# Transposes of two masks together, and small TensorE groups moved beside them

### What is the reference?

```python
# graph layer: x is (8192, 128), adj is (8192, 8192) int32
h = h_in @ W_att
e = h @ a_att[:F_] + (h @ a_att[F_:]).T
att = jnp.where(adj > 0, e, MASK_FILL)
att = jax.nn.softmax(att, axis=1)
h_prime = att @ h
emb = jax.nn.elu(h_prime)
...
# FFN layer, on the layernorm of x + the graph layer's result
sw = jax.nn.softmax((xm @ W_slice.T + b_slice) / temp, axis=-1)
st = jnp.einsum('bhnc,bhng->bhgc', fx, sw) / (snorm + 1e-05)[..., None]
...
out = jnp.einsum('bhgc,bhng->bhnc', ot, sw).transpose(0, 2, 1, 3).reshape(B, N, D_INNER)
return out @ out_w.T + out_b
```

### What was edited?

On TensorE, in every step but the first, the transposes of two masks are issued together at each fourth group, instead of one mask's at each second. The aggregate goes from group 6 to 4, the second split slices from 6 to 8, the transposes of x1n from 9 to 8, the logits from 17 and 23 to 16 and 20, with the maxima, exponentials, sums and weights that follow them on the other engines. VectorE makes each mask one earlier in its order (MLEAD 9 for 7, MHEAD 5 for 4).

```diff
-MLEAD = 7
-MHEAD = 4
+MLEAD = 9
+MHEAD = 5
...
-LOGITS = (17, 23)
-MAXIMA = (20, 26)
-EXPS = (22, 28)
-SUMS = (24, 30)
-WEIGHTS = (24, 30)
+LOGITS = (16, 20)
+MAXIMA = (19, 23)
+EXPS = (22, 26)
+SUMS = (24, 28)
+WEIGHTS = (24, 28)
...
-SPLIT_SLICES = (0, 6)
+SPLIT_SLICES = (0, 8)
...
             def first(e, n):
-                if n == 6:
+                if n == 4:
                     aggregate(e)
 
             def second(e, n, sums, general=False):
-                if n == 9:
+                if n == 8:
                     turn_x1n(e)
...
                 def stream(s, behind, final):
                     for n in range(NG):
-                        if n % GPM == 0:
-                            m = n // GPM + AHEAD
-                            if m < NM:
-                                transposes(s, m)
-                            elif not final:
-                                transposes(s + 1, m - NM)
+                        together = 2 if behind else 1
+                        if n % (together * GPM) == 0:
+                            for m in range(n // GPM + AHEAD, n // GPM + AHEAD + together):
+                                if m < NM:
+                                    transposes(s, m)
+                                elif not final:
+                                    transposes(s + 1, m - NM)
```

### Where does the old version spend its time?

The page is one execution under the profiler, slowest core; times in us unless marked ns, Lnnn a source line. Parts: engine busy times, 40 slices in busy tenths (PEclk is TensorE's granted clock), DMA queues, the critical chain, the costliest instruction groups (busy, mean ns, idle before and its releaser), DMA issues.

```text
span 933.9 us, 18732 instructions
## 1 busy us (share of the span) xinstructions
PE 888.3 (95%) x6013; PEld 714.4 (76%) x6013; DVE 759.1 (81%) x1466; ACT 692.3 (74%) x1157; POOL 280.4 (30%) x209
## 2 busy tenths in 40 slices
PE   6759999999999999999999999999999998789998
PEld 6637677777777777777777777777777776569998
DVE  5989556898989898989898899999998988754334
ACT  4348588979797979797978888888879794633331
POOL 0054013233333333343334242434243435300000
PEclk9869999999999999999999999999999998899999
DMA  6948999999999999999999999999999984126862
GB/s 204 362 188 334 395 357 400 409 395 410 412 410 412 409 413 409 412 410 412 410 412 409 413 410 411 412 411 411 411 412 410 412 300 161 56 95 252 308 207 91
DMA packets 92748, 326.08 MB, mean 349 GB/s; under 512 B 7816, under 2 KB 13320, under 8 KB 88864
## 3 DMA queue, kind: packets, MB, share of 16 engines
q1 hardware_dynamic: 85936, 301.41, 82.5%
q10 hardware_dynamic: 6768, 24.12, 6.4%
HBM read 301.39 MB, written 24.12 MB: 349 GB/s over the span
## 4 chain that ended last, share of the span: by engine, by line
PE 87%; DVE 7%; ACT 3%; issue 1%; DMA 1%; POOL 1%; SPq 0%; DVEq 0%; POOLq 0%; ACTq 0%
PE acc L1155 50%; PE pair L1155 14%; PE tp L1238 12%; PE pST L1155 5%; PE tp L1572 2%; ACT adjT L1002 1%; DVE vst L1614 1%; PE tp L1306 1%; PE tp L1155 1%; DVE xst L1608 1%; DMA xs<-in_x_dram 1%; PE pair L1269 1%; DVE mask L1655 0%; PE tp L1163 0%; ACT yy L930 0%
## 5 line engine op out<-in xcount | busy, mean ns | idle before, releaser
L1002 ACT ACTIVATE adjT<-tp 128x1024 fp32r<-128x1024 uint8 x512 | 493.7, 1035 | 53.2 <-PE acc L1155 46.3
L1155 PE MATMUL acc<-adjT,ghi 128*128 128x512 f32 x1024 | 425.3, 415 | 5.6 <-ACT adjT L1002 3.0
L1155 PE MATMUL acc<-adjT,glo 128*128 128x512 f32 x1024 | 403.3, 394 | 0.0
L1655 DVE TENSOR_SCALAR mask<-adj 128x2048 uint8<-128x2048 int32 x256 | 328.1, 1306 | 14.8 <-PE tp L1238 12.9
L1155 PEld LDWEIGHTS acc<-adjT,ghi 128*128 128x128 f32 x1024 | 193.8, 189 | 41.2 <-issue 3.5
L1155 PEld LDWEIGHTS acc<-adjT,glo 128*128 128x128 f32 x1024 | 194.2, 190 | 33.6
L1238 PEld LDWEIGHTS tp<-identb,mask 128*128 128x128 bf16 x2048 | 117.0, 99 | 71.1 <-issue 58.7
L1238 PE MATMUL tp<-identb,mask 128*128 128x128 bf16 x2048 | 160.7, 222 | 2.1 <-DVE flag L1745 2.1
L757 POOL TENSOR_TENSOR sw<-es,r 128x1024 f32<-128x1024 f32 x29 | 77.2, 2664 | 80.0 <-DVE r L1908 78.7
L717 POOL TENSOR_TENSOR c<-c,expo 128x8 f32<-128x8 f32 x16 | 36.4, 2278 | 118.5 <-ACT yy L930 118.5
L712 POOL TENSOR_TENSOR c<-c,expo 128x8 f32<-128x8 f32 x16 | 29.1, 1816 | 101.8 <-ACT c L920 98.9
(11 more groups left out here) (376 smaller groups left out, 1127.8 us busy)
## 6 DMA issues: line engine op xcount, KB each, us to landing
adj<-in_adj_dram SPq DMA_DIRECT2D x128, 2048.0 KB, 12.0
slice_weights_scratch<-sw ACTq DMA_DIRECT2D x15, 1024.0 KB, 8.0
swl<-slice_weights_scratch SPq DMA_DIRECT2D x9, 1024.0 KB, 7.1
inT<-slice_weights_scratch SPq DMA_DIRECT2D x6, 1024.0 KB, 6.9
xs<-in_x_dram SPq DMA_DIRECT2D x16, 256.0 KB, 6.6
xin<-in_x_dram ACTq DMA_DIRECT2D x16, 256.0 KB, 7.1
x_scratch<-x ACTq DMA_DIRECT2D x16, 256.0 KB, 6.4
out_dram<-lg SPq DMA_DIRECT2D x16, 256.0 KB, 2.6
```

The costliest lines, as they stand in the source:

```text
L1002: act.activation(adjT[:, n % NAT, :], tp8[m % NTP][:, n % GPM, :], ACT.Copy, bias=-FLOOR)\
L1155: return pe.matmul(out_ap, lhsT, rhs, start=start, stop=stop)
L1655: ts(mask[:, h % NMB, :, :], adjb[q % NBUF].rearrange("p (a h j) -> p a h j", a=TA, h=MPQ)[:, :, h % MPQ, :], 0, FLOOR, ALU.is_gt, ALU.add ...
```

### How long did it take before?

| what | value |
|---|---|
| median of 3 runs | 934.65 us |
| the profiled execution | 935.67 us, span 933.9 us |
| TensorE busy | 888.3 us (95%) |
| TensorE weight loads | 714.4 us (76%) |
| VectorE busy | 759.1 us (81%) |
| ScalarE busy | 692.3 us (74%) |
| GpSimd busy | 280.4 us (30%) |
| DMA | 326.08 MB, mean 349 GB/s |
| chain that ended last | PE 87%, DVE 7%, ACT 3% |

### What was predicted before the run?

The prediction took TensorE to bound the kernel where the change acts. Eight fewer returns to wide products at 0.08 us, 0.65 us a step, made 9.7 us over 15 steps; it forecast 925.5 us, range 921.5 to 931.0.

### What happened to the run time?

Run time went up by 6.2%.

| | before | after |
|---|---|---|
| median (6 runs each) | 934.58 us | 991.12 us |
| ratio, 95% interval | | 1.0617 [1.0593, 1.0641] |
| profiled execution, span | 935.67 us, 933.9 us | 990.73 us, 989.0 us |
| TensorE busy | 888.3 us | 903.3 us |
| VectorE, ScalarE busy | 759.1, 692.3 us | 731.6, 692.5 us |

A forecast was written before the change was run, and what follows sets the result against it.

The forecast's parts named there:

- TensorE bounds the kernel: Middle of the kernel: TensorE busy all 41.00 us of 41 at full clock, so instructions taken off it shorten the span.
- way back: On TensorE, first wide product after transposes takes 0.32 us, usually 0.23; eight fewer a step save 0.65 us, 9.7 in all.
- the logits' move: On TensorE, moving the logits' products was said to save nothing itself, as they are wide too.
- some slack: ScalarE (34.78 of 41 us busy) and VectorE (37.17) were said to have some, though ScalarE loses its lead behind the aggregate.
- counter-case: ScalarE or VectorE falls behind at the denser stretches; each of 15 steps loses 1 us, giving about 940 us with the gain.

### Why was the prediction wrong?

**What decided the time.** The kernel went from 934.6 to 991.1 us because the second half's softmax work was moved up. `es`, the buffer of exponentials, is one buffer for both halves of a step (only the last two steps have a second one). Between writing its first and its second content lie the first half's sums on VectorE and its weights on GpSimd. Before, those sums (place 24) stood ahead of the second maxima (26); the change put the second maxima at 23, ahead of them. So the first sums wait for another reduction and subtraction of 2.46 us, GpSimd starts that much later, and the chain from the first exponential to the free buffer takes 484.90 - 478.04 = 6.9 us where ScalarE has only four evictions, 3.7 us, to do. ScalarE stands in its program order for 3.2 us, its evictions stand behind it, and TensorE stands still for 3.2 us in each of thirteen steps. Turning the two round on VectorE, with all else of the change kept, gave 934.5 us; putting the whole softmax chain (logits, maxima, exponentials, sums and weights) back to its old places, with the pairs kept, gave 927.3 us; the moved chain alone in the kernel before gave 986.25 us.

**The prediction began from this: TensorE bounds the kernel, so what leaves it is time off the span.** Right for the kernel before, where TensorE was busy for all 41.00 us of a stretch of 41. It says nothing of work that is only moved, and that is where the loss came from.

**It then summed the gain: 0.08 us is lost at each way back from short instructions to the wide products, and pairs save eight of them a step, 9.7 us in all.** The mechanism was right, and the size a step nearly. With the old softmax places and fewer bytes of the adjacency loaded, a step takes 43.98 us, where the kernel before takes 44.69: 0.71 us, against 0.65 forecast. The count was short by one: a step of the kernel before has 18 ways back in its trace, a step with pairs 9, so nine are gone, and 9 x 0.08 is 0.72. What was missed is that the transfers allow hardly a shorter step. With the pairs, the old softmax places and all bytes the first full steps take 43.97 us; VectorE begins to wait for the adjacency in them, and most steps from 368 us on take about 44.8 us. This kernel gained 6.0 us; with a seventeenth of a step's bytes left out the gain was 12.0 us, against a kernel before of 932.93 us. This is VectorE's timeline of the kernel with the pairs, the old softmax places and all bytes, whose mean-and-variance rows (`mv`) come once a step:

```profile
242.30 0.38 DVE L1864 BATCH_NORM_AGGREGATE mv<-bst 128x2 f32<-128x6 f32 x4 [0.16 <-DVE bst L1860]
286.27 0.38 DVE L1864 BATCH_NORM_AGGREGATE mv<-bst 128x2 f32<-128x6 f32 x4 [0.16 <-DVE bst L1860]
293.11 1.23 DVE L1656 TENSOR_SCALAR mask<-adj 128x2048 uint8<-128x2048 int32 x1 [0.58 <-DMA adj<-in_adj_dram]
...
598.01 0.38 DVE L1864 BATCH_NORM_AGGREGATE mv<-bst 128x2 f32<-128x6 f32 x4 [0.16 <-DVE bst L1860]
642.81 0.38 DVE L1864 BATCH_NORM_AGGREGATE mv<-bst 128x2 f32<-128x6 f32 x4 [0.16 <-DVE bst L1860]
```

**Of the logits' move it said that it saves nothing itself.** True, and this is the step that failed: the move was taken as free because it saves nothing, and stands in the sum at no cost. Its price was never worked out. ScalarE's, VectorE's and GpSimd's places for the exponentials, maxima, sums and weights move with it, and only TensorE's side was summed up. By itself, in the kernel before, the move cost 53 us (986.25 us against 933.29).

**It gave ScalarE and VectorE some slack, and named as its counter-case 940 us, from a loss of 1 us a step.** The counter-case has ScalarE or VectorE falling behind, but for the wrong reason, the pairs' dense stretches, and with a third of the wait's 3.2 us. Slack read as busy share (34.78 of 41 us) does not help against a wait in program order. When ScalarE began to wait, at 481.7 us, TensorE had work until 483.9; the second exponentials and the eviction behind them took another 2.2 us by themselves (484.90 to 487.07), so nearly the whole wait reached TensorE. The kernel with the pairs and the old softmax places has no such loss.

**What the wait brought with it.** A wait of 3.2 us a step would have made the step about 44.0 + 3.2 = 47.2 us. Most steps take 49.5 us. After twelve of these thirteen waits TensorE came back at the lower of its two clocks. Its timeline after the change, once without and once with the fall:

```profile
487.11 0.50 PE L1155 MATMUL acc<-adjT,ghi 128*128 128x512 f32 x1 [3.17 <-ACT adjT L1002]
487.45 0.39 PE L1155 MATMUL acc<-adjT,glo 128*128 128x512 f32 x1
487.68 0.40 PE L1155 MATMUL acc<-adjT,ghi 128*128 128x512 f32 x1
...
534.56 0.80 PE L1155 MATMUL acc<-adjT,ghi 128*128 128x512 f32 x1 [3.18 <-ACT adjT L1002]
535.15 0.63 PE L1155 MATMUL acc<-adjT,glo 128*128 128x512 f32 x1
535.58 0.63 PE L1155 MATMUL acc<-adjT,ghi 128*128 128x512 f32 x1
```

Products follow one another by 0.23 us in the first case and by 0.43 us in the second. The granted clock of the second stretch, by windows (length, TensorE's busy us and instructions, granted clock, DMA share, GB/s):

```profile
534.60:538.10 3.50, 3.50 (x8) 0.50 1.02 391
```

That is 1.2 GHz for 2.4. The step around the first case, from one first mean-and-variance row to the next, took 547.01 - 499.83 = 47.18 us and its neighbour with the fall 596.66 - 547.01 = 49.65 us, so the clock adds some 2.5 us to the 3.2 us of the wait. The Trainium skill, page "TensorE: Matmul & The Clock Gate", section "HAM oscillation — how this bites in real kernels", describes this pattern, a wait in each turn of a loop after which the engine restarts at half rate; the trace agrees, by its 0.50 behind a wait of 3.18 us, in all but one of the thirteen.

Summed up for a step: 44.7 before, 0.7 less by the pairs, 3.2 more by the wait, some 2.5 more by the clock, 49.7 us against the 49.5 of most steps. Over the 15 steps between the first and the last copy of the accumulator the kernel took 838.2 - 113.5 = 724.7 us where it took 777.8 - 114.1 = 663.7, 61.0 more. The tail behind them was shorter, 989.0 - 838.2 = 150.8 us where it was 933.9 - 777.8 = 156.1, which was not followed.

### What carries over to other kernels?

When a group of work is moved in an engine's order, follow its data through every engine and back to the buffer that it reuses, and compare that round trip with the work that the writer has between its two writes; a busy share hides it. Work of the half that frees a buffer goes ahead of work of the next half that is to fill it. And before a gain on the bounding engine is summed up, ask how far the next resource is away: here the transfers were within 1% of setting the step (steps of 44.8 us where VectorE waited for them, 44.69 before).

### What did the runs show of the hardware?

In windows of 50 us in the middle the transfers gave 410 to 412 GB/s, both in the kernel before and with the pairs and the old softmax places, where VectorE waited for them. In the kernel before no mask waits for a load, and yet a step of 44.69 us moves about 18.36 MB, which is 411 GB/s: it ran at their limit without a wait to show it. The sign was the time to landing of a load, whose median grew from 12.1 to 17.2 us when the pairs had made the first steps 1.6% shorter. Windows of the middle with the pairs and the old softmax places (start and end, length, TensorE's busy us, granted clock, DMA share, GB/s):

```profile
250.00:300.00 50.00, 50.00 (x334) 1.00 1.03 411
500.00:550.00 50.00, 49.35 (x326) 1.00 1.02 411
```

The Trainium skill, page "DMA: Bandwidth & Descriptors", section "Where 436 GB/s comes from", gives 435 GB/s as the ceiling of the path into on-chip memory; these runs stayed some 6% below it. The same section says that for transfers between HBM and on-chip memory the HBM side binds, at some 358 GB/s; the 411 GB/s measured here, with one core at work, lie above that, and the measurement decides.

Two waits of almost the same length, 3.17 and 3.18 us, left TensorE once at full and once at half clock. Shorter waits could bring the fall too: with the moved softmax chain alone in the kernel before, TensorE stood still for 2.74 to 2.77 us in each of 13 steps, and after five of them its products followed one another by 0.43 us and not by 0.23. Its steps took 47.7 us where the clock stayed up.
